# Four graph layers on one core: the setup before the node stage reordered, gate logits moved into the first edge stage, loads on two queues

### What does this kernel compute?

```python
# edges are sorted by dst
# layer 0: sum of the source rows, a linear map, layernorm
agg_h = segment_sum(feature[src], dst); h = agg_h @ W.T + b; h = layernorm(h) * gamma + beta
# layer 1: messages scaled by a small network of the edge's length, and by its direction
rhat = edge_vec / (norm(edge_vec) + 1e-12)
emb = exp(-0.5 * ((clip(r, 0, 1)[:, None] - centers) / sigma) ** 2) * NB ** 0.5 * (r <= R_MAX)[:, None]
w = mlp(emb)                                   # silu, silu, linear
# layer 2: mean over a node's edges
mean = segment_sum(x[src], dst) / maximum(segment_sum(ones, dst), 1.0)[:, None]
f = layernorm(gelu(mean @ W_l + b_l + x @ W_r)) + x
# layer 3: gated messages and a GRU
h = relu(layernorm(concat(x[src], x[dst], edge_attr) @ W1 + b1))
gate = sigmoid(edge_attr @ gate_w + gate_b)    # 64 attributes of an edge, one gate
agg = segment_sum((h @ W2 + b2) * gate, dst); x_new = gru(agg, x)
# after every layer: x = layernorm(x + layer(x, ...))
```

### What was edited?

Setup work is reordered, and part of it is moved into later stages. Loads of constants are issued from two engines (SP and ACT) instead of mostly SP, and the edge list goes first. The vector engine starts on the edge list before the constants have come, and runs forward and backward scans before one joining round through PE instead of two; a count is worked out as last minus first plus one. The gate logits, seven chunks of 128x1792 in setup, become one 128x256 product and sum for each of the 49 groups of edge stage 0. The gates' sigmoid, running sums and split go to the drains of edge stages 0, 1 and 2, and the folding of two weights of layer 3 to the drain of stage 2. The first node loads and the index loads of stage 0 are issued in setup; POOL waits for its own last node sum and no longer for the node stores before it gathers for stage 0, and waits for those stores before its first scatter.

```diff
         @block.sync
-            for t, source in CONST_TILES:
-                sp.dma_start(t[:, :], source).then_inc(su["loaded"].sem, 16)
-            sp.dma_start(rhat[:, :, :].rearrange("p t c -> p (t c)"), A["edge_vec"]).then_inc(su["loaded"].sem, 16)
-            for c in range(CHUNKS):
-                if c >= U:
-                    sp.wait_ge(*su["t_logit"](c - 1))
-                sp.dma_start(attr_rows[c % U][:, :, :], A["attr"].rearrange("(p t) k -> p t k", p=P)
-                             [:, c * PER_CHUNK:(c + 1) * PER_CHUNK, :]).then_inc(su[f"t_attr_in{c % U}"].sem, 16)
+            sp.dma_start(rhat[:, :, :].rearrange("p t c -> p (t c)"), A["edge_vec"]).then_inc(su["t_vec_in"].sem, 16)
+            sp.dma_start(dst_own[:, :], by_part(A["dst_line"][:, 1:EDGES_PAD + 1])).then_inc(su["t_dst_in"].sem, 16)
+            for t, source in CONST_TILES[:CONST_HALF]:
+                sp.dma_start(t[:, :], source).then_inc(su["loaded"].sem, 16)
...
+            for u in range(U):
+                node_load(u, u, 0)
+            for u in range(U):
+                idx_load(0)(u, u, 0)
             tables_done(sp)
...
+            def attr_rows_load(g, u, use):
+                reuse(sp, s0["logit"], g)
+                sp.dma_start(attr_rows[u][:, :, :], A["attr"][edges_of(g), :].rearrange("(j p) k -> p j k", p=P)).then_inc(s0d["attr_in"][u].sem, 16)
             def s0_step(at):
-                at(-1, idx_load(0))
+                at(-1, unless_first(idx_load(0)))
                 at(-1, emb_load)
+                at(-1, attr_rows_load)
...
             pipeline(sp, s0_step, EDGE_GROUPS, 3, -1)
+            sp.wait_ge(*su["g_tiles"](1))
+            for h in range(2):
+                sp.dma_start(by_tile(gate_line, h), gate_tiles[:, h, :]).then_inc(su["g_st"].sem, 16)
             slots_done(sp, 0)
+            sp.wait_ge(*su["g_st"](32))
+            sp.dma_start(gate_part[:, :], by_part(gate_line)).then_inc(su["g_in"].sem, 16)
         @block.gpsimd
             pipeline(pool, node_step, NODE_GROUPS, 4, -1)
-            node_phase_done(pool)
+            pool.wait_ge(*nd["y0"](N))
...
+                    if k == 0 and isinstance(g, int) and g == 0:
+                        node_phase_done(pool)
                     if tiles[0] == 0:
                         apart(pool, *x_ready(g + 1))
         @block.scalar
+            for t, source in CONST_TILES[CONST_HALF:]:
+                act.dma_start(t[:, :], source).then_inc(su["loaded"].sem, 16)
...
             pipeline(act, s0_step, EDGE_GROUPS, 3)
+            act.wait_ge(*s0["logit"](E))
+            act.activation(gates[:, :], gates[:, :], ACT.Tanh, bias=gate_bh[:, 0:1], scale=0.5).then_inc(su["g_tanh"].sem, 1)
         @block.vector
-            dve.wait_ge(*su["loaded"](16 * CONST_LOADS))
...
+            dve.wait_ge(*su["b0_in"](16))
+            dve.bn_stats(empty_st[:, :], rows["b0"][:, :]).then_inc(su["e_stats"].sem, 1)
...
+            dve.wait_ge(*su["t_vec_in"](16))
+            dve.tensor_tensor(sq_vec[:, :, :], rhat[:, :, :], rhat[:, :, :], ALU.mult).then_inc(su["sq"].sem, 1)
+            dve.wait_ge(*su["sq"](1))
+            dve.tensor_reduce(norm[:, :], sq_vec[:, :, :], mybir.AxisListType.X, ALU.add).then_inc(su["ssum"].sem, 1)
...
+            dve.scalar_tensor_tensor(totals, run_last, 1.0, run_first[:, :], ALU.add, ALU.subtract).then_inc(su["t_count"].sem, 1)
...
-            weights = gate_row[:, :].unsqueeze(1).broadcast_to((P, PER_CHUNK, ED))
-            for c in range(CHUNKS):
-                rows_in = attr_rows[c % U]
-                dve.wait_ge(*su[f"t_attr_in{c % U}"](16 * (c // U + 1)))
-                dve.tensor_tensor(rows_in[:, :, :], rows_in[:, :, :], weights, ALU.mult).then_inc(su["t_weighted"].sem, 1)
-                dve.wait_ge(*su["t_weighted"](c + 1))
-                dve.tensor_reduce(logits[:, c * PER_CHUNK:(c + 1) * PER_CHUNK], rows_in[:, :, :],
-                                  mybir.AxisListType.X, ALU.add).then_inc(su["t_logit"].sem, 1)
...
+            def gate_logits(g, u, use):
+                dve.wait_ge(*s0d["attr_in"][u](16 * (use + 1)))
+                dve.tensor_tensor(attr_rows[u][:, :, :], attr_rows[u][:, :, :], gate_row[:, :].unsqueeze(1).broadcast_to((P, G, ED)),
+                                  ALU.mult).then_inc(s0["weighted"].sem, 1)
+                dve.wait_ge(*s0["weighted"](g + 1))
+                dve.tensor_reduce(gates[:, tiles_of(g)], attr_rows[u][:, :, :], mybir.AxisListType.X, ALU.add).then_inc(s0["logit"].sem, 1)
...
                 at(0, select)
                 at(0, select_mean)
+                at(0, gate_logits)
                 at(1, sum_of_squares(0, square2, s0, 1, s0["sq2"]))
```

More of the change, by code:

```diff
@@ L213, in build @@
         dst_own, dst_prev = (sb(n, [P, PER_PART], I32) for n in ("dst_own", "dst_prev"))
[L214 to L220, removed]
+        same, goes_on, run_first, run_gates, gate_part, zeros_part = (
+            sb(n, [P, PER_PART]) for n in ("same", "goes_on", "run_first", "run_gates", "gate_part", "zeros_part"))
+        attr_rows = pair("attr_rows", [P, G, ED])
+        ends = sb("ends", [P, 4])
+        ends_row = sb("ends_row", [1, 4, P])
+        into_row = sb("into_row", [1, P + 1])
+        from_row = sb("from_row", [1, P + 1])
         into = sb("into", [P, 2])
[L222 to L225, removed]
+        gate_ends = sb("gate_ends", [P, 1])
+        gate_ends_row = sb("gate_ends_row", [1, P])
+        gate_into_row = sb("gate_into_row", [1, P + 1])
+        gate_into = sb("gate_into", [P, 1])
         tile_no = sb("tile_no", [P, NT])
@@ L305, in build @@
         edge_no, goes_next = (bG[0][:, 2 * n:2 * n + 2, :].rearrange("p j d -> p (j d)")[:, 0:PER_PART] for n in range(2))
-        totals, last_count = (bE[0][:, 2 * n:2 * n + 2, :].rearrange("p j d -> p (j d)")[:, 0:PER_PART] for n in range(2))
+        totals, first_no = (bE[0][:, 2 * n:2 * n + 2, :].rearrange("p j d -> p (j d)")[:, 0:PER_PART] for n in range(2))
         last_no, to_end = (bG[1][:, 2 * n:2 * n + 2, :].rearrange("p j d -> p (j d)")[:, 0:PER_PART] for n in range(2))
@@ L339, in build @@
                         (gate_row, A["gate_w"].broadcast_to((P, ED)))]
-        CONST_LOADS = len(rows) + len(CONST_TILES) + len(RADIAL_TILES) + 2
+        CONST_HALF = len(CONST_TILES) // 3
+        CONST_LOADS = len(rows) - 1 + len(CONST_TILES) + len(RADIAL_TILES) + 1
         def flat(t):
@@ L400, in reuse_dma @@
                 eng.wait_ge(*sem[u](each * use))
[L404 to L413, removed]
+        su = signals("go loaded consts ident scaled empty root root_eps rinv rhat", 0)
+        su.update(signals("e_stats=vr e_mv=vr01 e_add=vr012 e_rstd=trs e_norm=m2 e_gamma=l_mm sq=in_mm ssum=yt w0_mm=h_mm w0_center=fg b_split=relu*8 b_split3=up b0_in=gs_in0*16 t_vec_in=gs_in1*16 t_dst_in=dst_in0*32 "
[5 rows of a table added]
                           "t_last_in=cols_in0*32 t_last_mm=rows_mm t_tail=sq2 t_tail_idx t_is_end t_tail_st=cols_in1*32 "
-                          "t_dtile_in=idx_in1*64 t_before=rs1 t_mask=rs2 t_mask_st=x_in0*32 "
[1 row of a table added]
                           "zeroed*2 t_r_in*16 t_far*2 t_clip t_away t_emb0 t_emb1 t_emb t_emb_st*16 "
-                          "w2_mm w2_t*2 w2ih_mm w2ih*2 third*2 b9_split*7 b9_done g9_split*5 g9_st*48", 1))
[2 rows of a table added]
         E, N = EDGE_GROUPS, NODE_GROUPS
@@ L521, in _ @@
                 sp.dma_start(by_tile(goes_on_line, h), mask_tiles[:, h, :]).then_inc(su["t_mask_st"].sem, 16)
[L522 to L545, removed]
+            sp.wait_ge(*su["t_emb"](1))
+            sp.dma_start(emb_lines.rearrange("c (p t) -> p c t", p=P), emb_part[:, :, :]).then_inc(su["t_emb_st"].sem, 16)
             def node_load(g, u, use):
@@ L578, in idx_load, with unless_first, node_store, stage @@
                 return stage
+            def unless_first(stage):
+                return lambda g, u, use: None if isinstance(g, int) and g < U else stage(g, u, use)
+            for u in range(U):
+                node_load(u, u, 0)
+            sp.wait_ge(*su["t_tail"](1))
+            for h in range(2):
+                sp.dma_start(by_tile(tail_line, h), tail_tiles[:, h, :]).then_inc(su["t_tail_st"].sem, 16)
+            sp.wait_ge(*su["t_last_st"](16))
+            sp.wait_ge(*su["t_dtile_in"](64))
+            for u in range(U):
+                idx_load(0)(u, u, 0)
+            tables_done(sp)
+            def node_store(ready, table_, buf, done):
+                def stage(g, u, use):
+                    sp.wait_ge(*ready(g + 1))
+                    sp.dma_start(node_rows(table_, g), flat(buf[u])).then_inc(done[u].sem, 16)
+                return stage
+            def node_step(at):
+                at(-2, unless_first(node_load))
+                at(2, node_store(nd["x3"], x3_table, bF, ndd["x3_st"]))
+                at(4, node_store(nd["x"], out, bO, ndd["x_st"]))
+                at(0, node_store(nd["x1"], x1_table, bW, ndd["x1_st"]))
```

(156 more changed lines are left out.)

281 lines of the change are left out of this document (104 added, 177 removed), and 8 rows, old and new, of the table su.

### What does the profiler show before the change?

One profiled execution on the slowest core, in us unless ns is written; L12 is line 12 of the kernel. 1 busy time (PEld: TensorE's weight loads), 2 busy tenths in 40 slices (PEclk: granted clock), 3 DMA queues, 4 the chain that ended last, 5 costly groups with the idle time before them and its releaser, 6 DMA issues. The chain is left out here.

```text
span 3394.4 us, 65302 instructions
## 1 busy us (share of the span) xinstructions
PE 2661.6 (78%) x13416; PEld 1825.3 (54%) x13416; DVE 2415.3 (71%) x9641; ACT 1616.1 (48%) x3587; POOL 2499.5 (74%) x3006
## 2 busy tenths in 40 slices
PE   0599999999996777777775777757775799999996
PEld 0366666666664444444444666645553556655563
DVE  6599999999995565656554998946665466666664
ACT  0388888888884333333332232334443344444443
POOL 4488888888885777777775777668876567676774
PEclk9999999999997555555555999989998899999998
DMA  4244444444433445454543777645553333333331
GB/s 120 82 142 143 143 143 141 141 140 140 140 137 109 137 136 147 142 146 142 147 146 111 199 196 192 187 131 151 153 151 109 86 82 86 81 86 89 91 90 37
DMA packets 401363, 438.92 MB, mean 129 GB/s; under 512 B 98859, under 2 KB 256544, under 8 KB 401311
## 3 DMA queue, kind: packets, MB, share of 16 engines
q1 hardware_dynamic: 356191, 354.78, 34.1%
q0 software_dynamic: 43968, 83.05, 9.9%
q10 hardware_dynamic: 1152, 0.52, 0.1%
HBM read 237.28 MB, written 208.53 MB: 131 GB/s over the span
## 5 line engine op out<-in xcount | busy, mean ns | idle before, releaser
L744 POOL TENSOR_TENSOR rstd<-vv,neg_half 128x4 f32<-128x4 f32 x539 | 562.0, 1043 | 45.0
L785 POOL DMA_INDIRECT bA<-x_table,idx x392 | 380.5, 971 | 134.3 <-issue 104.9
L1788 DVE SCALAR_TENSOR_TENSOR sums<-mask,sums,ps 128x128 f32<-128x128 bf16 x980 | 309.4, 345 | 172.2 <-PE ps L1214 156.4
L936 ACT ACTIVATE square<-ps 128x512 f32<-128x512 f32 x294 | 177.6, 604 | 419.9 <-PE ps L1241 292.5
L814 POOL DMA_INDIRECT out<-bF,scat x196 | 196.8, 1004 | 145.0 <-ACT bF L927 100.2
L1240 PE MATMUL ps<-w_center,sums 128*128 128x128 f32 x392 | 154.8, 498 | 184.5 <-DVE sums L1788 184.5
L1643 DVE TENSOR_REDUCE mv<-square 128x4 f32<-128x512 f32 x294 | 196.7, 669 | 121.3 <-ACT square L936 121.3
L785 POOL DMA_INDIRECT bW<-x_table,idx x196 | 201.0, 1025 | 89.5 <-issue 46.5
L1019 ACT COPY xt<-ps 128x512 f32<-128x512 f32 x196 | 113.9, 581 | 312.7 <-PE ps L1091 286.2
L814 POOL DMA_INDIRECT x_table<-bW,scat x196 | 195.0, 995 | 75.8 <-issue 58.7
L1240 PEld LDWEIGHTS ps<-w_center,sums 128*128 128x128 f32 x392 | 97.6, 309 | 277.4 <-issue 227.5
(11 more groups left out here) (313 smaller groups left out, 7838.7 us busy)
## 6 DMA issues: line engine op xcount, KB each, us to landing
x_table<-bF SPq DMA_DIRECT2D x196, 256.0 KB, 2.0
x_table<-bW SPq DMA_DIRECT2D x98, 264.0 KB, 2.4
bA<-in_x SPq DMA_DIRECT2D x98, 256.0 KB
x_table<-bD SPq DMA_DIRECT2D x98, 256.0 KB, 2.7
out<-bO SPq DMA_DIRECT2D x98, 256.0 KB
mask<-goes_on_line SPq DMA_DIRECT2D x196, 128.0 KB
bS<-same_run SPq DMA_DIRECT2D x98, 256.0 KB
bC<-x_table SPq DMA_DIRECT2D x98, 256.0 KB
```

Source lines behind the costliest of these rows:

```text
L744: pool.tensor_tensor(rstd[n][u][:, 0, :], vv[n][u][:, 0, :], neg_half[:, 0:G], ALU.pow).then_inc(s[f"rs{m}"].sem, 1)
L785: pool.indirect_dma_start(out=buf[u][:, j, :], out_offset=None, in_=table_, in_offset=bass.IndirectOffsetOnAxis(ap=idx[u][:, col + j:col + ...
L936: act.activation(flat(target[u]), flat(ps[u][source]), ACT.Square).then_inc(done.sem, 1)
L1788: dve.scalar_tensor_tensor(sums[h][u][:, j, :], mask[u][:, j, :], before, ps[u][b][:, j, :], ALU.mult, ALU.add).then_inc(s["sums"].sem, 1)
```

### What were the times without the change?

| What | Value |
|---|---|
| time, median of 3 runs | 3396.44 us |
| the profiled execution's own time, and its span | 3396.29 us, 3394.4 us |
| busy share of the span: PE, DVE, ACT, POOL | 78%, 71%, 48%, 74% |
| setup, 0 to 113.7 us: busy PE, DVE, ACT, POOL | 11.6, 65.6, 4.8, 34.0 us |
| edge stage 0, 500 us of it (1100 to 1600): busy PE, DVE, ACT, POOL | 374.1, 298.5, 178.3, 380.6 us |
| granted TensorE clock there, and in the node stage | 0.54, 1.00 |

### What was predicted before the run?

A serial setup was taken to bound the kernel; 75 us off setup plus 5 us off the node stage's end, minus 4 us for edge stage 0 and drains, gave 76 us less: 3320 us, range 3307 to 3337 us.

### What happened to the run time?

Run time went down by 2.2%.

The changed kernel takes 3319.56 us, median of four runs (3316.05 to 3321.42), against 3397.65 us of four runs before; the ratio is 0.9776, 95% interval 0.9764 to 0.9787. The profiled execution of the changed kernel has a span of 3314.3 us (before 3394.4), 80.1 us less; the medians differ by 78.1 us.

A forecast was written before the change was run, and what follows sets the result against it.

The forecast's parts named there:

- the setup was a serial line: Setup: serial work bounds the kernel; first node sum at about 39 us instead of 113.7, taking off 75 us.
- must now start early and would end near 38 us: Setup: POOL's 31.7 us square root, not shortened, can start near 6 us and so ends near 38 us.
- the tables would be ready at about the same time: Setup: tables ready at about the square root's end, near 38 us, though their constants still arrive near 20 us.
- the edge list was expected early: Setup: early edge list and single joining round should take most of what remains ahead of the node stage.
- about 5 us go at the end of the node stage: Node stage's end: POOL's 5.8 us wait for the first indices goes, about 5 us less.
- the 0.7 us of logits a group fit into the vector engine's wait in edge stage 0: Edge stage 0: 34 us of added vector work should fit the 2.3 us a group waited for the squares.
- 4 us lost there and in the drains: Edge stage 0 and its drains: an allowance of 4 us for the added work.
- The way to a slower time that it named: Edge stage 0: logits and loads stretch 49 rounds by over 1.6 us, giving about 3402 us; slower 0.03.

### Why the prediction held

The main cause is the setup before the node stage: the first node sum came at 39.6 us instead of 113.7, 74.1 of the 80.1 us by which the profiled span fell. The forecast was 3320 us and the time 3319.56 us. That it came within 1 us is partly luck: the runs of the changed kernel alone spread over 5 us, and terms that were missed stand on both sides of the sum, as told below.

That the setup was a serial line, in which the gate logits cost their whole length: right. With the seven chunks and their loads taken out of the old kernel and nothing else changed, the first node sum came 32.1 us earlier and the time fell from 3399.2 to 3369.87 us. The other 42 us, by the timelines, come from order and from work that went elsewhere: 31.1 us because the first scan of the edge list no longer stands behind the constants and the work on them (16.63 instead of 47.73 us), 13.2 us between it and the last table, with one joining round instead of two, and 2.4 us lost at the end. No run took these apart.

That POOL's square root over 196 columns, 31.7 us, must now start early and would end near 38 us: right. It ran from 7.25 to 38.97 us. Put behind the wait for the constants, it moved the first node sum to 61.2 us and the time to 3339.57 us.

That the tables would be ready at about the same time: right, to 0.6 us. With the square root over 16 columns only (2.92 us) the first node sum still came at 39.07 us, held by the last table line, and the time was 3318.3 us. The forecast had one detail wrong on the way: the edge list was expected early, but the vector engine waited until 15.8 us for its shifted copy. It mattered little, as the square root held the first node sum until 38.97 us in any case.

That about 5 us go at the end of the node stage, as POOL no longer waits for the first indices: right. The wait of 5.8 us fell to 0.2 us, 5.6 us less. In the profiled pair the stage is 7.3 us shorter, but that is more than the change is worth: over all traces it took 949.6 and 950.7 us with the old setup and 943.0 to 946.6 us (mean 944.5) with the new one, 5.7 us less on average. Part of the scatter is TensorE's clock. In the old kernel's trace the pairs of matmuls of the last node group, after a wait of 2.19 us for the vector engine, went from 0.46 to 0.63 us each, and the granted clock, 1.00 (2.4 GHz) up to 1050 us, was 0.72 from there to the end of the stage, between that level and 1.2 GHz; in the new kernel the same group, after the same wait, ran at 0.39 us a pair with the clock at 1.00, 2.0 us in all instead of 3.3. That does not come from the change: with the logits taken out of the old setup the group ran at 0.39 us a pair too, and in the new kernel with the short square root most of its pairs took 0.64 us.

That the 0.7 us of logits a group fit into the vector engine's wait in edge stage 0, with 4 us lost there and in the drains: nearly right in size, not in mechanism. The logits took 0.84 us a group and did fit; the wait before the sum of squares fell from 2.3 to 1.4 us. But the stage grew by 5.5 us, because the first scatter of a group, on POOL, often starts while the product runs and then takes up to 0.31 us longer (1.33 against 1.02 us); with the product and the sum cut to one column the scatters' mean went back from 1027 to 998 ns and the stage to 769.5 us, 1.1 us above the old kernel. The prediction looked for room on the engine that got the work, and not at what that work does to the engine that sets the pace. The way to a slower time that it named, a round of this stage longer by over 1.6 us, did not come about: 5.5 us over 49 groups are 0.11 us a round. (Its sum was loose: 49 times 1.6 us are 78 us, which added to 3320 us gives about 3398 us, not 3402.)

The Trainium skill, "SBUF — State Buffer", section "Who interferes with whom", states that a vector instruction with two SBUF inputs contends with a GpSimd instruction that reads SBUF. The trace agrees: the product has both its inputs in SBUF, the scatter reads its row numbers there, and it took 1.26 instead of 1.02 us. The runs show the delay, not the port.

What was not forecast: edge stage 1 became 3.3 us shorter. In the traces of the five kernels with the new setup that span was 383.6 to 384.7 us, in the two with the old setup 387.7 and 389.2 us, so it belongs to the change. The traces suggest the same effect with the opposite sign. POOL's gathers in this stage fell from 1025 to 973 ns on average. In the old kernel 38 of the 196 started with more than 0.1 us left of a vector product of 0.55 us that has both inputs in SBUF, and took 1.23 us on average; in the new one 7 did, and took 0.99 us. Gathers that started in a product with one input in PSUM took 0.94 to 0.95 us. So the setup's new order seems to have shifted the two engines against each other here; no run tested it, and why they shifted stays open.

That the second queue for the constants matters: the forecast gave it no term of its own, and it has none. With all constants on one queue again the time was 3319.19 us.

### What carries over to other kernels?

A setup is costed like any stage: write down what each engine must have done before the first useful instruction, and start the longest piece with the fewest inputs first; here that was a 31.7 us square root which needed one load. When two lines have been brought to the same end, as here to 0.6 us, the next microsecond needs both of them shortened. Work moved into an engine's wait is free only if it does not slow the engine that paces the stage: look at what runs beside it there. And a difference between one trace and another is the change's only if the other traces show it too: the clock at the end of the node stage differed between two kernels with the same order of work.

### What did the runs show of the hardware?

- POOL's power operation took 31.72 us for 128x196 and 2.92 us for 128x16; between these two it is 0.16 us a column ((31.72 - 2.92) / 180).
- A vector product of 0.42 us with two SBUF inputs lengthened an indirect DMA instruction on POOL that started in it, by 0.24 us when 0.36 us of it were left, by 0.11 us when 0.25 us were left and not at all when 0.13 us were left (1.26, 1.13 and 1.02 against 1.02 us). A vector sum of 0.42 us with one SBUF input, wholly beside such an instruction, did not lengthen it (1.02 us). Neither did a product that started 0.18 us after the instruction (1.02 us).
- A delay ahead of a wait can vanish in it: in SP's program, 3.5 us at the store of the last edge numbers became 0.4 us at the tail line.
